# Second pair of modulation products behind four score tiles, and the statistics of the later rows ahead of the query blocks

## The diff under test

On VectorE the loop `norm_1(1..3)`, three instructions for each 128 rows, moves from behind the four query-block instructions to ahead of them, and so ahead of the wait on `q_full` (the query projection). On TensorE `modulations(1)`, two fp32 products of 128 x 128, moves from between the projections and the warm-up products "k" to behind the fourth score tile. Nothing is added or removed, and every wait stays as it is.

```diff
             normalise_1(0)
             modulation(0)
+            for q in range(1, NQ):
+                norm_1(q)
             dve.wait_ge(s["q_full"], 1)
             for j in range(FIRST_BLOCKS):
                 dve.scalar_tensor_tensor(
                     out=QB[:, j, :, :], in0=pY[:, QL * j:QL * j + QL].unsqueeze(1).to_broadcast([P, QH, QL]), scalar=col("bq"),
                     in1=col("headmask").unsqueeze(2).to_broadcast([P, QH, QL]), op0=ALU.add, op1=ALU.mult)\
                     .then_inc(s["qb_first"], 1)
-            for q in range(1, NQ):
-                norm_1(q)
             for st in range(STEPS):
...
             begin_busy("h", pY[:, 0:P])
             pe.wait_ge(s["w_first"], n_first)
             project_kq(0)
-            modulations(1)
             begin_busy("k", F[:, 0, 0:P])
             for H in range(TILES * AHEAD):
                 scores(H)
+                if H == TILES - 1:
+                    modulations(1)
                 begin_busy("s%d" % H, F[:, 0, 0:P])
             transposed_input(1)
```

## The computation

```python
mod = (silu(c) @ wmod).reshape(8, 6, 1, 128)
sa, ca, ga, sb, cb, gb = (mod[:, i] for i in range(6))
ga, gb = (2 * (g >= 0) - 1) * maximum(abs(g), 0.25)      # for each of the two
h = layernorm(x) * (1 + ca) + sa
q, k, v = h @ Wq.T + bq, h @ Wk.T + bk, h @ Wv.T + bv    # 16 heads of 8
scores = where(causal, -inf, q k.T / sqrt(8))            # 512 x 512 for each head
x = x + ga * ((softmax(keep_top_32(scores)) @ v) @ Wo.T + bo)
h = layernorm(x) * (1 + cb) + sb
x = x + gb * (sum of top 2 of 8 experts, weighted, + shared expert)(h)
```

## Baseline

| what | value |
|---|---|
| median of 3 runs | 241.89 us (240.7 to 242.56) |
| profiled execution, slowest core | 240.0 us |
| cores in it | 236.7 to 240.0 us |
| TensorE busy | 218.1 us, 91% |
| VectorE busy | 213.2 us, 89% |
| ScalarE busy | 163.4 us, 68% |
| GpSimd busy | 130.7 us, 54% |

### Profiler output for the unedited kernel

One profiled execution on the slowest core, in us unless ns is written; L12 is line 12 of the kernel. 1 busy time (PEld: TensorE's weight loads), 2 busy tenths in 40 slices (PEclk: granted clock), 3 DMA queues, 4 the chain that ended last, 5 costly groups with the idle time before them and its releaser, 6 DMA issues. The chain is left out here.

```text
span 240.0 us, 5568 instructions; the slowest of 8 cores (236.7 to 240.0 us)
## 1 busy us (share of the span) xinstructions
PE 218.1 (91%) x1642; PEld 193.4 (81%) x1642; DVE 213.2 (89%) x867; ACT 163.4 (68%) x515; POOL 130.7 (54%) x259
## 2 busy tenths in 40 slices
PE   7998999899979999999997998979997898897996
PEld 6986787789758888797877886977896897896895
DVE  3589999999999999999999999999999999603684
ACT  2346887767756995877875979766744788554471
POOL 3821999954403766253973666873703686548100
PEclk9999999999999999999999999999998899999999
DMA  4792000000000000000000000000000000000000
GB/s 117 171 290 80 1 1 3 1 4 1 0 0 3 1 3 1 3 0 0 1 4 0 4 11 0 4 0 0 4 0 0 15 1 0 3 0 1 3 11 11
DMA packets 3635, 4.53 MB, mean 19 GB/s; under 512 B 643, under 2 KB 3213, under 8 KB 3606
## 3 DMA queue, kind: packets, MB, share of 16 engines
q1 hardware_dynamic: 3174, 3.87, 5.9%
q10 hardware_dynamic: 432, 0.31, 0.5%
HBM read 3.92 MB, written 0.26 MB: 17 GB/s over the span
## 5 line engine op out<-in xcount | busy, mean ns | idle before, releaser
L572 DVE MATCH_REPLACE8 WORK<-TOPV,WORK 128x48 f32<-128x48 f32 (+29 forms) x180 | 76.5, 432 | 0.0
L564 DVE MAX8 TOPV<-WORK 128x8 f32<-128x48 f32 (+29 forms) x180 | 70.8, 436 | 0.0
L1071 PE MATMUL pO<-VX,PT 128*128 128x128 f32 x320 | 46.6, 278 | 0.7
L1028 PE MATMUL pS<-KT,QB 128*128 128x128 f32 (+24 forms) x116 | 40.2, 428 | 4.7 <-ACT S L800 3.4
L1071 PEld LDWEIGHTS pO<-VX,PT 128*128 128x128 f32 x320 | 40.9, 192 | 2.0 <-ACT PT L835 1.9
L1059 PE MATMUL pT<-minus_ident,WORK 128*128 128x128 f32 x252 | 37.2, 279 | 1.4 <-ACT WORK L827 1.2
L471 POOL TENSOR_TENSOR rsum<-ORAW,minus_one 128x4 f32<-128x4 f32 x15 | 15.2, 1012 | 40.4 <-ACT ORAW L840 40.4
L491 POOL TENSOR_TENSOR fu<-fa,fc 128x128 f32<-128x128 f32 x39 | 17.9, 458 | 31.6 <-ACT fc L902 26.7
L1059 PEld LDWEIGHTS pT<-minus_ident,WORK 128*128 128x128 f32 x252 | 32.4, 193 | 3.2 <-ACT WORK L827 2.9
L835 ACT ACTIVATE PT<-pT 128x128 f32<-128x128 f32 (+3 forms) x64 | 27.9, 437 | 10.1 <-PE pT L1059 8.8
L800 ACT ACTIVATE S<-pS 128x80 f32<-128x80 f32 (+29 forms) x58 | 23.4, 404 | 12.7 <-PE pS L1029 12.7
(11 more groups left out here) (175 smaller groups left out, 452.0 us busy)
## 6 DMA issues: line engine op xcount, KB each, us to landing
w_w<-in_w SPq DMA_DIRECT2D x3, 832.0 KB
w_wmod_cols<-in_wmod_cols ACTq DMA_DIRECT2D x2, 128.0 KB, 4.0
xres<-in_x SPq DMA_DIRECT2D x4, 64.0 KB, 2.9
out<-osum SPq DMA_DIRECT2D x4, 64.0 KB, 1.5
xin<-in_x SPq DMA_DIRECT2D x1, 192.0 KB, 5.0
w_wmod_rows<-in_wmod_rows SPq DMA_DIRECT2D x1, 128.0 KB
xin<-in_x SPq DMA_DIRECT2D x1, 64.0 KB, 2.7
w_ident<-in_ident SPq DMA_DIRECT2D x1, 64.0 KB, 3.3
```

The lines of the kernel that those rows point to most:

```text
L564: dve.max(TOPV[:, slot, k, 8 * r:8 * r + 8], src[:, slot, k, 0:n]).then_inc(s["search"], 1)
L572: dve.match_replace(out=WORK[:, slot, k, 0:n], in_to_replace=TOPV[:, slot, k, 8 * r:8 * r + 8], in_values=src[:, slot, k, 0:n], imm_value= ...
L1028: pe.matmul(bank[:, 0:wide], QB[:, j, :, :], KT[:, g, 0:wide], start=True, stop=False)
L1071: ins = pe.matmul(pO[:, VW * k:VW * k + VW], PT[:, H % 2, P * c:P * c + P], VX[:, c, k % NG, :], start=c == 0, stop=c == blocks - 1)
```

## Expected

It took TensorE's chain to the eighth score copy as the bound: first tile 0.1 to 0.4 us earlier, plus 0.5 us of modulation products, moves that copy +0.1 to +0.4 us. Expected 242.2 us, between 240.6 and 244.0.

## Timing with the edit

Change in run time: +0.56%.

The changed kernel takes 243.0 us (median of 17 runs, 241.74 to 245.07) against 242.26 us of the kernel before (17 runs, 240.7 to 242.69). The ratio of the two is 1.0056, with a 95% interval of 1.0037 to 1.0075: about 0.6% slower. The ratio of the two medians alone is smaller, 1.0031. Ratios leave out the runs far above the fastest of their kernel (254.58 us with TensorE's half alone, 247.44 us with more warm-up, 255.93 us of the kernel before), while the medians given with the experiments hold them.

The account below looks back on a forecast made before the run.

Parts of the forecast that it names:

- the later rows: Rows VectorE now needs first: transfer lands at 7.6 to 8.0 us, query blocks start at 9.4 to 9.8, not 8.73.
- the starting phase: Stretch before VectorE searches almost without pause from 13.8 us; set by the eighth score tile's copy at 13.37 us.
- The rival: Later rows land before 7 us on the slowest core, all 0.5 to 1 us earlier, about 241.1 us; no separate chance.
- the moved modulation pair: Modulation products between score tiles 4 and 5 on TensorE: four instructions at the faster rate, 0.5 us.
- the last copy: ScalarE's copy of the eighth score tile, 13.37 us before; claimed to move by +0.1 to +0.4 us.
- TensorE's hole ahead of the first tile: TensorE idle before the first score tile, put at 0.3 to 0.6 us.
- a slow rate that stays: After the hole, TensorE's products may keep half rate, 0.25 us each against 0.12: up to 2 us, minority of cases.

Follow-up runs that it names:

- TensorE's half alone: Against the kernel before, only the second modulation pair moves behind the fourth score tile, VectorE's order as before; 242.48 us, ratio 1.001.
- more warm-up: Against the whole change, 4 fp32 warm-up products instead of 2 ahead of the first tile; 242.8 us, ratio 1.0028 to the kernel before.

## Review

### Why the prediction was right, and where it was undersized

The main cause of the loss is that VectorE's new order makes the query blocks wait for the transfer of the later rows. With that order alone, the modulation pair left in its old place, the kernel took 1.0038 of the time before (1.0013 to 1.0062). With the whole change but the wait for the transfer taken out of VectorE's early path (the statistics are then computed from rows that are already there), it took 0.9997 (0.9976 to 1.0018); with the wait in, 1.0056 (1.0037 to 1.0075). How the loss divides between the later start of the tiles and the clock is not shown by a run of its own; the figures for it are below.

- That the starting phase ends with the copy of the eighth score tile, and that the rest follows at a fixed distance: right. A core ends about 225.5 us after that copy, before and after, as long as its clock doesn't fall late.
- That the later rows land at 7.6 to 8.0 us and hold the query blocks until 9.4 to 9.8: right within 0.3 us. They landed at 7.3 to 7.9, and the blocks began at 9.1 to 9.7. The figure was read on one core, though: in the same execution of the kernel before, the transfer took 4.6 to 5.0 us on seven cores and 6.1 us on core 6, so a landing at 8.7 us was on record. The rival, a landing ahead of 7 us on the slowest core, was seen on no core.
- That the moved modulation pair costs 0.5 us among the tiles: right. From the first tile to the eighth copy the time grew from 3.20 to 3.72 us. With the pair moved and VectorE's order left alone, cores on which the early products are slow got that back ahead of the first tile (from the start of the query blocks to the eighth copy 4.45 and 4.47 us instead of 4.30 to 4.64), the others lost 0.3 us (4.17 to 4.18 instead of 3.89 to 3.90), and the kernel took 1.001 of the time before (0.9992 to 1.0028).
- That VectorE gains nothing from having the statistics out of the way, because it waits for score tiles: right. In all kernels its first replacement comes 0.4 us after the eighth copy.
- That the last copy moves by +0.1 to +0.4 us: right for the latest of the cores which keep their clock at the start; it went from 13.70 to 13.90 us, and over all runs the slowest core without a fall went from 239.1 to 239.4 us. The three earliest cores, at 11.1 to 11.5 us before, lost more; after, none copies its eighth tile ahead of 13.28.
- The step that failed is the size of TensorE's hole ahead of the first tile, put at 0.3 to 0.6 us, and with it the weight of the clock, called up to 2 us "in a minority of cases". The hole was reckoned on one core, where four early products took about 1 us, and there it was right: on the four cores that were still slow, or had just become fast, the hole was 0.27 to 0.43 us. On the cores where four took 0.61 us, TensorE was through with its work at 7.8 to 8.2 us and stood still for 1.9 to 2.0 us on three of them (core 0, done at 9.15, for 1.0 us). On these three of eight cores the granted clock then fell to 1.2 GHz, and the eighth copy came at 15.0 to 15.5 us. The forecast took the danger to be a slow rate that stays. That came on one core, and cost 0.35 us: its first tile still ran slow. On the three it was the full rate at first, for one to four tiles, and then a fall, at a cost of 1.6 us. A minority of cores is enough when the slowest of eight sets the time: cores with a fall rose from 1.4 to 3.1 of 8 in a run, and the slowest core from 240.0 to 240.8 us, while the slowest core without a fall moved by 0.3. The count holds falls late in the kernel too, which the kernel before also has; in the two profiled executions the falls at the start went from 0 to 3 cores. So +0.3 us was forecast, and the ratio says +1.4 us (0.0056 of 242.26), the medians +0.7.

With twice as many warm-up products ahead of the tiles, otherwise the whole change, 1.45 of 8 cores had a fall, but the kernel still took 1.0028 (1.0008 to 1.0049). Its cores without a fall were also later (239.7 us at the slowest, against 239.4). In its profiled execution the two cores with 239.7 us are those whose later rows landed at 8.3 to 8.4 us; whether that is chance or comes of the change is left open. So is what a fall at the start is worth by itself, as no run took away the falls and nothing else.

The Trainium skill, "TensorE: Matmul & The Clock Gate", section "HAM oscillation — how this bites in real kernels", describes a kernel in which waits for transfers between stretches of products put the clock gate back to half rate, so that the next stretch starts at it. This trace agrees that the clock falls behind such a wait (2.0 us of standstill on core 2, then 0.57 as the mean granted clock of the four microseconds from 11 us). It differs in when: the next stretch started at the full rate here and fell one to four tiles later.

### What to carry to other kernels

Work moved into an engine's idle time must have its inputs there at that time; look up when its transfer lands, and whether the next thing on that engine is what another engine waits for. An idle engine ahead of a critical instruction isn't free if what fills the gap can be late. On a kernel timed by its slowest core, read the change on all cores: here a core that loses its clock for a few microseconds can decide the time.

### What was not expected of the hardware

- The early fall of the granted clock came after TensorE's standstill, when work had resumed. Over the six kernels' profiled executions it was seen behind standstills of 1.88, 2.00, 2.00, 2.06 and 2.73 us ahead of the first tile, and not behind those of 1.01, 1.46, 1.51 and 1.59 us or shorter ones; it cost about 1.6 us each time up to the eighth copy (a distance from the first tile of 4.83 us instead of 3.21 to 3.28 with the modulation pair in its old place, 5.36 instead of 3.72 with it moved).
- At the start four products can take 1 us instead of 0.61, while the profile gives a granted clock of 1.00. On core 2 before, the four warm-up products at 9.34 us still took 0.99 us (so the slow rate lasted almost to the first tile at 10.16, and not only to 9.34 as the forecast has it); on core 0 before, those at 7.86 us took 0.61. Read the slow start from the durations and not from the clock column. Which cores are late to speed up differed between the profiled executions: the warm-up products just ahead of the first tile were slow, 0.99 to 1.06 us for four, on core 2 before and on core 3 after.
- The same transfer of the later rows, issued at 2.57 us, took 4.6 to 6.6 us over the cores and kernels. Where VectorE waited for it, it landed between 7.3 and 8.4 us, so what hangs on it moved by a microsecond; in kernels where nothing early waited for it, it came as late as 8.7 us (before, core 6) and 9.2 us (without the wait, core 7).
